# Folded two-layer LoRA kernel: a new column order and finer transfers for the first weight chunks, and an earlier place for half 1's transposes

## The diff under test

The columns of a weight chunk are laid out anew: output block 0, then in B, then output blocks 1 to 4, then in A. Chunks 0 and 1 each come in three transfers (384, 512 and 384 columns); chunks 2 and 3 stay whole. Every chunk is now split in three pieces instead of two (chunk 0 had four). TensorE takes the 256 column products of chunks 0 and 1 ahead of the 384 column ones, and starts on each piece as it is ready. The transposes of half 1, and their high and low parts, move from behind `m_tile(1)` to directly behind u of half 0 in all three lists. The arithmetic and the number of matmuls stay.

```diff
-    SPLITS = ["out01 0", "inA 0", "out234 0", "inB 0", "out 1", "in 1", "out 2", "in 2", "out 3", "in 3",
-              "route", "x0", "x1", "B"]
+    SPLITS = ["out0_inB 0", "out 0", "inA 0", "out0_inB 1", "out 1", "inA 1", "out0_inB 2", "out 2", "inA 2",
+              "out0_inB 3", "out 3", "inA 3", "route", "x0", "x1", "B"]
...
-        AT_IN_A = 2 * P
-        AT_OUT_2 = AT_IN_A + 384
-        AT_IN_B = AT_OUT_2 + 3 * P
+        AT_OUT_1 = P + WB
+        AT_IN_A = AT_OUT_1 + KC * P
...
+        C_IN_B, C_IN_A = slice(P, AT_OUT_1), slice(AT_IN_A, 2 * W)
+        C_OUT0_INB, C_OUT = slice(0, AT_OUT_1), slice(AT_OUT_1, AT_IN_A)
...
-            sp.dma_start(fold_f[:, 0, C_OUT01], w_fold[0][:, C_OUT01]).then_inc(out01_in, 16)
-            sp.dma_start(fold_f[:, 0, C_IN_A], w_fold[0][:, C_IN_A]).then_inc(inA_in, 16)
-            sp.dma_start(fold_f[:, 0, C_OUT234], w_fold[0][:, C_OUT234]).then_inc(out234_in, 16)
-            sp.dma_start(fold_f[:, 0, C_IN_B], w_fold[0][:, C_IN_B]).then_inc(inB_in, 16)
-            for k in range(1, KC):
+            for k in range(2):
+                sp.dma_start(fold_f[:, k, C_OUT0_INB], w_fold[k][:, C_OUT0_INB]).then_inc(out0_inB_in[k], 16)
+                sp.dma_start(fold_f[:, k, C_OUT], w_fold[k][:, C_OUT]).then_inc(out_in[k], 16)
+                sp.dma_start(fold_f[:, k, C_IN_A], w_fold[k][:, C_IN_A]).then_inc(inA_in[k], 16)
+            for k in range(2, KC):
                 sp.dma_start(fold_f[:, k, :], w_fold[k]).then_inc(fold_in[k], 16)
...
             gated_high(0)
             square_z(0)
             u_high(0)
+            gated_high(1)
             square_z(1)
             square_z(2)
             square_m(0)
             square_z(3)
             square_m(1)
-            gated_high(1)
             square_m(2)
...
             gated_low(0)
             add_bias(0)
             u_low(0)
+            gated_low(1)
             add_bias(1)
             add_bias(2)
             finish(0)
             add_bias(3)
             finish(1)
-            gated_low(1)
             finish(2)
...
+            def fold_chunk_B_first(k):
+                pe.wait_ge(hi_done, split_no(f"out0_inB {k}"))
+                fold_B(k, 0, HI, HI)
+                pe.wait_ge(lo_done, split_no(f"out0_inB {k}"))
+                fold_B(k, 0, HI, LO)
+                fold_B(k, 0, LO, HI)
+                pe.wait_ge(hi_done, split_no(f"out {k}"))
+                for b in range(1, FC):
+                    fold_B(k, b, HI, HI)
+                    fold_B(k, b, HI, LO)
+                pe.wait_ge(lo_done, split_no(f"out {k}"))
+                for b in range(1, FC):
+                    fold_B(k, b, LO, HI)
+                pe.wait_ge(hi_done, split_no(f"inA {k}"))
                 for b in range(FC):
-                    for i, j in PRODUCTS:
-                        fold_B(0, b, i, j)
+                    fold_A(k, b, HI, HI)
+                    fold_A(k, b, LO, HI)
+                pe.wait_ge(lo_done, split_no(f"inA {k}"))
+                for b in range(FC):
+                    fold_A(k, b, HI, LO)
...
-            fold_first_chunk()
-            for k in range(1, KC):
+            for k in range(2):
+                fold_chunk_B_first(k)
+            for k in range(2, KC):
                 fold_chunk(k)
...
             u_half(0)
+            transpose_gated(1)
             z_of_gated(1)
             z_of_gated(2)
             m_tile(0)
             z_of_x(3)
             z_of_gated(3)
             m_tile(1)
-            transpose_gated(1)
             m_tile(2)
```

More of the change, by code:

```diff
@@ L131, in lora_ffn_kernel @@
         ps = ctx.enter_context(nc.psum_tensor("ps", [P, 8, 512], F32))
[L133 to L137, removed]
+        out0_inB_in = [sem(f"out0_inB_in{k}") for k in range(2)]
+        out_in = [sem(f"out_in{k}") for k in range(2)]
+        inA_in = [sem(f"inA_in{k}") for k in range(2)]
+        fold_in = {k: sem(f"fold_in{k}") for k in range(2, KC)}
         route_landed = sem("route_landed")
@@ L179, in lora_ffn_kernel @@
         block = ctx.enter_context(nc.Block())
-        AT_IN_A = 2 * P
-        AT_OUT_2 = AT_IN_A + 384
-        AT_IN_B = AT_OUT_2 + 3 * P
+        AT_OUT_1 = P + WB
+        AT_IN_A = AT_OUT_1 + KC * P
         def out_cols(b):
-            at = b * P if b < 2 else AT_OUT_2 + (b - 2) * P
+            at = 0 if b == 0 else AT_OUT_1 + (b - 1) * P
             return slice(at, at + P)
-        C_OUT01, C_IN_A = slice(0, AT_IN_A), slice(AT_IN_A, AT_OUT_2)
-        C_OUT234, C_IN_B = slice(AT_OUT_2, AT_IN_B), slice(AT_IN_B, 2 * W)
-        C_FIRST, C_SECOND = slice(0, AT_OUT_2), slice(AT_OUT_2, 2 * W)
+        C_IN_B, C_IN_A = slice(P, AT_OUT_1), slice(AT_IN_A, 2 * W)
+        C_OUT0_INB, C_OUT = slice(0, AT_OUT_1), slice(AT_OUT_1, AT_IN_A)
         @block.sync
         def _(sp):
-            sp.dma_start(fold_f[:, 0, C_OUT01], w_fold[0][:, C_OUT01]).then_inc(out01_in, 16)
-            sp.dma_start(fold_f[:, 0, C_IN_A], w_fold[0][:, C_IN_A]).then_inc(inA_in, 16)
-            sp.dma_start(fold_f[:, 0, C_OUT234], w_fold[0][:, C_OUT234]).then_inc(out234_in, 16)
-            sp.dma_start(fold_f[:, 0, C_IN_B], w_fold[0][:, C_IN_B]).then_inc(inB_in, 16)
-            for k in range(1, KC):
+            for k in range(2):
[3 more added lines that the diff above has]
+            for k in range(2, KC):
                 sp.dma_start(fold_f[:, k, :], w_fold[k]).then_inc(fold_in[k], 16)
@@ L282, in square_m @@
                 act.activation(norm[:, t, :], norm2[:, t, :], ACT.Sqrt).then_inc(norm_done, 1)
[L284 to L287, removed]
-            for k in range(1, KC):
-                for cols in (C_FIRST, C_SECOND):
-                    split_hi(fold[:, k, HI, cols], fold_f[:, k, cols], fold_in[k])
+            for k in range(KC):
+                split_hi(fold[:, k, HI, C_OUT0_INB], fold_f[:, k, C_OUT0_INB], out0_inB_in[k] if k < 2 else fold_in[k])
+                split_hi(fold[:, k, HI, C_OUT], fold_f[:, k, C_OUT], out_in[k] if k < 2 else fold_in[k])
+                split_hi(fold[:, k, HI, C_IN_A], fold_f[:, k, C_IN_A], inA_in[k] if k < 2 else fold_in[k])
             act.wait_ge(route_landed, 16)
@@ L425, in finish @@
                                              op0=ALU.mult, op1=ALU.add).then_inc(out_done, 1)
[L427 to L432, removed]
+            for k in range(KC):
+                for name, cols in ((f"out0_inB {k}", C_OUT0_INB), (f"out {k}", C_OUT), (f"inA {k}", C_IN_A)):
                     split_lo(name, fold[:, k, LO, cols], fold_f[:, k, cols], fold[:, k, HI, cols])
@@ L494, in fold_B @@
                     mm.then_inc(M_summed, 1)
[L496 to L507, removed]
-                    for i, j in PRODUCTS:
-                        fold_A(0, b, i, j)
-                pe.wait_ge(lo_done, split_no("inB 0"))
-                for b in range(FC):
-                    for i, j in PRODUCTS:
-                        fold_B(0, b, i, j)
+            def fold_chunk_B_first(k):
[12 more added lines that the diff above has]
+                pe.wait_ge(hi_done, split_no(f"inA {k}"))
+                for b in range(FC):
+                    fold_A(k, b, HI, HI)
[3 more added lines that the diff above has]
+                    fold_A(k, b, HI, LO)
             def fold_chunk(k):
-                pe.wait_ge(lo_done, split_no(f"in {k}"))
+                pe.wait_ge(lo_done, split_no(f"inA {k}"))
                 for b in range(FC):
@@ L655 @@
     w_in = np.concatenate([V.T, C.transpose(1, 0, 2).reshape(O, E * R)], axis=1)
-    w_fold = np.concatenate([w_out[:, :2 * P], w_in[:, :384], w_out[:, 2 * P:], w_in[:, 384:]],
-                            axis=1).reshape(KC, P, -1)
+    w_fold = np.concatenate([w_out[:, :P], w_in[:, 384:], w_out[:, P:], w_in[:, :384]], axis=1).reshape(KC, P, -1)
     a_route = np.concatenate([A.reshape(E * R, D).T, Wr.T], axis=1).reshape(KC, P, -1).transpose(1, 0, 2).reshape(P, -1)
```

## The computation

```python
# first layer: base product plus LoRA of the two best of 8 experts (rank 16)
base = einsum('btd,od->bto', x, W)
logits = einsum('btd,ed->bte', x, Wr) + 5.0 * one_hot(language_ids)
topw, topi = top_k(logits, 2);  gates = scatter(softmax(topw), topi)
h = einsum('btd,erd->bter', x, A)
y = base + 2.0 * einsum('bter,bte,eor->bto', h, gates, B)
# second layer
z = einsum('bsd,od->bso', y, W2) + b
u = einsum('bsd,edr->ebsr', y, A2)
m = einsum('ebsr,ero,e->bso', u, B2, p_scores)
gamma = minimum(0.5 * norm(z) / (norm(m) + 1e-6), 1.0)
out = x + z + gamma * m
```

## Where the time went without the edit

| | |
|---|---|
| time, median of 3 runs | 82.54 us (80.95 to 83.73) |
| the profiled execution's own time | 80.51 us |
| its span | 78.7 us |
| mean granted TensorE clock | 0.983 |
| TensorE matmul busy | 70.4 us (89%) |
| weight load busy | 59.4 us (76%) |
| VectorE busy | 43.3 us (55%) |
| ScalarE busy | 33.6 us (43%) |
| GpSimd busy | 11.6 us (15%) |

### One profiled run, no edit

One profiled execution on the slowest core, in us unless ns is written; L12 is line 12 of the kernel. 1 busy time (PEld: TensorE's weight loads), 2 busy tenths in 40 slices (PEclk: granted clock), 3 DMA queues, 4 the chain that ended last, 5 costly groups with the idle time before them and its releaser, 6 DMA issues.

```text
span 78.7 us, 1055 instructions
## 1 busy us (share of the span) xinstructions
PE 70.4 (89%) x374; PEld 59.4 (76%) x374; DVE 43.3 (55%) x119; ACT 33.6 (43%) x73; POOL 11.6 (15%) x15
## 2 busy tenths in 40 slices
PE   6999679999999999999999999996899999999300
PEld 2279579999999999888888778873688888888000
DVE  0252599279999068999030260637916332719860
ACT  6441885779983022240003359267072016091400
POOL 4000000000000000000006057060060015060530
PEclk9999999999999999999999999999999999999985
DMA  0989999999970000000000000030330300110603
GB/s 16 290 222 390 381 432 437 403 289 347 393 272 16 0 0 0 4 8 0 0 0 0 0 0 0 0 133 0 137 133 0 133 8 0 59 74 35 231 0 133
DMA packets 4085, 9.80 MB, mean 124 GB/s; under 512 B 368, under 2 KB 1136, under 8 KB 3824
## 3 DMA queue, kind: packets, MB, share of 16 engines
q1 hardware_dynamic: 4080, 9.73, 33.8%
HBM read 7.63 MB, written 2.10 MB: 124 GB/s over the span
## 4 chain that ended last, share of the span: by engine, by line
PE 59%; DVE 9%; issue 9%; DMA 7%; ACT 6%; POOLq 2%; SPq 2%; POOL 2%; DVEq 1%; ACTq 0%
PE ps L552 21%; PE ps L483 10%; PE ps L581 9%; PE ps L531 7%; PE ps L491 7%; DMA fold_f<-w_fold 7%; PE ps L534 3%; DVE z_b L412 3%; POOLq L75 2%; ACT fold_f L271 2%; DVE fold L337 2%; PE ps L595 2%; DVE x_out L423 2%; POOL x_out L232 2%; ACT fold_f L278 1%
## 5 line engine op out<-in xcount | busy, mean ns | idle before, releaser
L552 PE MATMUL ps<-M,x 128*128 128x512 f32 x96 | 23.3, 392 | 0.0
L552 PEld LDWEIGHTS ps<-M,x 128*128 128x128 f32 x96 | 17.9, 188 | 3.7
L232 POOL TENSOR_TENSOR x_out<-x_out,z_b 128x512 f32<-128x512 f32 x8 | 10.8, 1353 | 63.3 <-DVE z_b L412 63.3
L483 PE MATMUL ps<-fold 128*128 128x384 f32 x60 | 11.5, 341 | 1.2 <-DVE fold L337 1.2
L271 ACT ACTIVATE fold_f<-z_b 128x512 f32<-128x512 f32 x7 | 4.4, 632 | 18.4 <-DVE z_b L412 18.3
L483 PEld LDWEIGHTS ps<-fold 128*128 128x128 f32 x60 | 10.2, 189 | 2.4 <-DVE fold L337 1.7
L337 DVE TENSOR_TENSOR fold<-fold_f,fold 128x640 fp32r<-128x640 f32 (+2 forms) x10 | 6.6, 690 | 6.7 <-ACT fold L238 6.6
L412 DVE TENSOR_TENSOR z_b<-ps,bias_b 128x512 f32<-128x512 f32 x8 | 5.4, 685 | 5.6 <-PE ps L552 5.6
L238 ACT ACTIVATE fold<-fold_f 128x640 fp32r<-128x640 f32 (+2 forms) x10 | 6.0, 627 | 4.4 <-DMA fold_f<-w_fold 4.3
L491 PE MATMUL ps<-fold 128*128 128x256 f32 x60 | 7.8, 282 | 0.0
L491 PEld LDWEIGHTS ps<-fold 128*128 128x128 f32 x60 | 7.6, 190 | 0.0
(11 more groups left out here) (55 smaller groups left out, 66.2 us busy)
## 6 DMA issues: line engine op xcount, KB each, us to landing
x_f<-x SPq DMA_DIRECT2D x2, 1024.0 KB, 10.5
x_out<-x_tok SPq DMA_DIRECT2D x2, 1024.0 KB, 16.1
fold_f<-w_fold SPq DMA_DIRECT2D x3, 640.0 KB, 6.4
out<-x_out SPq DMA_DIRECT2D x7, 256.0 KB, 2.0
fold_f<-w_fold SPq DMA_DIRECT2D x2, 192.0 KB, 2.5
route_f<-route_in SPq DMA_DIRECT2D x1, 288.0 KB, 7.7
fold_f<-w_fold SPq DMA_DIRECT2D x2, 128.0 KB, 2.9
B_f<-ffn_B SPq DMA_DIRECT2D x1, 256.0 KB, 11.4
```

What stands on the lines that cost most here:

```text
L232: pool.tensor_tensor(x_out[:, t, :], x_out[:, t, :], z_b[:, t % 3, :], ALU.add).then_inc(xz_done, 1)
L483: mm = pe.matmul(ps[:, a_bank(b), 0:384], fold[:, k, i, out_cols(b)], fold[:, k, j, C_IN_A], start=first, stop=last, skip_group_check=True)
L552: return pe.matmul(ps[:, Z_BANKS[t % 3], :], lhs, M[:, k, j, 0:O], start=(k == 0 and (i, j) == PRODUCTS[0]), stop=(k == KC and (i, j) == P ...
```

## A guess before measuring

TensorE, busy 89% of the span, was taken to bound the kernel. 82.5 - 1.5 (fold) - 1.0 (half 1) = 80.0 us, range 78.4 to 81.9.

## On the chip

Change in run time: -3.5%.

| | before | after |
|---|---|---|
| time, median | 81.88 us (80.95 to 83.73, 4 runs) | 78.31 us (78.02 to 78.39, 4 runs) |
| ratio | | 0.9651, 95% interval 0.9600 to 0.9703 |
| the profiled execution's own time | 80.51 us | 78.02 us |
| its span | 78.7 us | 76.2 us |
| TensorE matmul busy | 70.4 us (89%) | 69.9 us (92%) |

The kernel got faster by 3.5%. The ratio is of undisturbed runs, and two of the four of the kernel before, 82.54 and 83.73 us, were disturbed, so the medians show more than the change gave. By the ratio the change saves 2.8 us of 81.1 us (2.4 to 3.3); between the two profiled executions the span shrank by 2.5 us. These rows of the timeline after show its head (start, length, engine, line, operation, idle before); they answer to the earlier trace rows.

A forecast was written before the change was run, and what follows sets the result against it.

The forecast's parts named there:

- 1.5 us in the fold: Fold, chunks 0 and 1: 2.0 us lost over four ideal chunks, 0.3 to 0.5 us of waits kept; gain 1.5 us.
- half 1: the wait of 1.03 us goes: Half 1: TensorE's wait for the gated transposes' low part disappears, the transposes' own time stays; gain 1.0 us.
- sooner data can't start the fold earlier: Fold start: warm-up products run to 4.34 us and the fold begins at 4.18 us, so no gain from earlier data.
- 0.3 to 0.5 us of small waits in chunk 0: Chunk 0 of the fold: TensorE still has small waits totalling 0.3 to 0.5 us after the change.
- nothing at chunk 1, its wait goes: Chunk 1 of the fold: TensorE's 1.22 us wait for low parts disappears, the late transfer being covered by 256 column products.
- perhaps 0.1 us is lost at M's low parts: After the fold: VectorE begins M's low parts at 21.50 us, fold ends near 22.2 us; perhaps 0.1 us lost.
- The way to slower that was named: Added cuts delay transfers, x lands 2.7 us late, logits 1 us later, half 1's wait moves: 83.5 us; slower 0.05.

## Afterwards

### Why the prediction was right in direction, and where its terms were off

The prediction said 2.5 us saved, 80.0 us, as the sum of 1.5 us in the fold and 1.0 us at half 1; the 0.1 us that it feared for at the start of M's low parts isn't in its sum. The kernel takes 0.9651 (0.9600 to 0.9703) of the time of the one before, 2.8 us less by that ratio; the medians are 78.31 us and 81.88 us. Both places gave time, as forecast. The sum held (2.47 us between the two traces), the terms did not: each was off by about 0.7 us, in opposite directions, so that the sum came out right is luck.

**The main cause.** TensorE is the bound, and two waits on its stream went away. The larger share is the earlier place of half 1's transposes. From the start of u of half 0 to the start of u of half 1 the kernel before took 16.45 us and the one after 14.77 us; with the transposes moved alone it was 14.77 us, with the weight change alone 16.45 us. So 1.68 of the 2.47 us come from there, whatever the head does. The rest, 0.79 us in this pair, is the weight change: z of tile 0 starts at 30.29 us instead of 31.10. This part varies from one execution to the next. z of tile 0 began at 31.10 and 31.87 us in two executions of the old weight order and at 30.29, 30.40 and 30.74 us in three of the new one. By itself the weight change gave a ratio of 0.9857 (0.9736 to 0.9979), which is 1.2 us (0.2 to 2.1) of 81.1 us, and that with the 1.68 us is about the 2.8 us of the timed runs.

**Step "half 1: the wait of 1.03 us goes" was mis-sized: 1.68 us.** Two terms were missing. The wait cost more than its label: z of x for tile 4 has 12 products, which take 2.72 us from start to start elsewhere (50.41 to 53.13 us after), but its z with gated h began 3.94 us later before (51.52 to 55.46), 1.22 us too late, and the next product group lost another 0.13 us while the pipe filled again. That makes the 1.35 us that the kernel with the transposes behind m of tile 0 saved (16.45 to 15.10 us). The idle label counts from the modelled end of the last product (51.52 + 2.91 = 54.43 us, 1.03 us before 55.46), and in a stream that never stops the next start comes before that end (53.13 us, where 50.41 + 2.88 is 53.29). And the transposes' place right behind u of half 0 gave 0.33 us more: TensorE had waited 0.48 us (a weight load, so it doesn't stand in PE's own row of waits) for u's low part ahead of m of tile 0, and the transposes, 0.44 us on the chain of work, now fill that time. The prediction had looked at the extra time the transposes take there and not at the hole they fill.

**Step "sooner data can't start the fold earlier" was wrong, by 0.40 us in our favour.** The fold began at 3.78 us instead of 4.18. The first product before had waited for its data: its weight load has 0.74 us of idle time, ended by ScalarE's high part, and in another execution of the old order, with later data, the fold began at 4.76 us. In six executions of the new order it began at 3.78 to 3.82 us. The 4.34 us at which the row of the warm-up products ends is a modelled end that overlaps the next group.

**Step "0.3 to 0.5 us of small waits in chunk 0" was mis-sized: 1.05 us.** From the first product of chunk 0 to the first of chunk 1 it took 5.44 us (3.78 to 9.22) where 4.39 us of work lie. ScalarE waited 1.32 us for the 384 columns of in A and began on them at 5.94 us. This eats the earlier start and more. The time lost before was also read too high: the prediction counted 4.66 us for chunk 1, from 10.29 us in the timeline to 14.95 us in the chain, but the timeline has chunk 2 begin at 14.79 us, so chunk 1 took 4.50 us, and the fold before lost 1.84 us over four ideal chunks and not 2.0. The fold after loses 1.06 us. With the 0.40 us of the earlier start that is 1.18 us, and chunk 3 begins 1.18 us sooner instead of 1.5.

**Step "nothing at chunk 1, its wait goes" held** in every execution that has the three transfers. Two things stand behind it. With the 256 column products first and three splits, the time from the start of ScalarE's work on chunk 1 to chunk 2's first product was 5.55 us, against 6.88 us before, in an execution that had chunk 1 in one transfer and all else as after. And the pieces seem to guard against a late landing. With chunk 1 in one transfer, one execution had the data at 7.8 us and lost nothing; another, on another chip, had it at 9.1 us and started chunk 3 at 19.08 us, where four executions with the pieces have 18.00 to 18.48 us. Its four timed executions gave a ratio of 0.9772 (0.9729 to 0.9814), against 0.9651 with the pieces, which is close to what 1.68 us at half 1 give alone (0.979). What makes the landing of the 640 KB move between 7.8 and 9.1 us the runs don't show, nor whether the same delay would have met three transfers.

**Step "perhaps 0.1 us is lost at M's low parts" was mis-sized: 0.37 us.** From chunk 3 to z of tile 0 the kernel before took 11.92 us, the one after 12.29 us. VectorE's list of x, x, ffn_B and M runs 7.26 us behind x's first copy, before (14.23 to 21.50, rounded) and after (14.69 to 21.95), and x landed 0.46 us later, while the fold ended earlier. With ffn_B's low part taken behind M's the stretch was 11.91 us, so the loss is this wait and nothing else. That x landed later isn't shown to come from the change: in two executions of the old transfers ScalarE began on x at 14.23 and 15.06 us. The wait depends on the execution too. In one with the transposes behind m of tile 0, where the fold ended at 22.87 us, it was gone (11.92 us); in the one with the weight change alone it was largest (12.44 us).

**The way to slower that was named** (the added cuts hold the transfers up, x lands 2.7 us late, the logits begin 1 us later) didn't come about: x landed 0.46 us later and the logits began 0.93 us earlier.

**The base.** 80.0 us was worked out from a median of 82.54 us, where the ratio compares with 81.1 us (executions of 80.95 and 81.21 us). From that base the same 2.5 us would have given 78.6 us. The measured 78.31 us lies just below the stated 78.4 us, mostly for this reason; the other 0.3 us are what the timed runs saved beyond 2.5 us.

### What to carry to other kernels

- On the engine that sets the end, measure a wait by the distance between the starts of the groups on both sides of it, with and without the wait, and not by the idle label: here 1.03 us labelled was 1.35 us. Look at the weight loads' waits too.
- An engine with no free time gains twice when independent work is put where it waits for another engine, once for the hole filled and once for the result that is then ready early.
- When one engine gets earlier, look for the next engine whose list started from a transfer, since that list doesn't move; and time a variant whose gain hangs on a landing more than once, and on more than one chip, before you believe it.

### What the runs showed of the hardware

- The landing of the early weights varies between executions. ScalarE's start on the whole 640 KB of chunk 1 was at 7.91 us before, at 8.68 us with the same weight code and the transposes moved, and at 7.81 and 9.14 us in two executions of one kernel on two chips. The first 192 KB of the new order were much steadier: ScalarE started on them between 3.13 and 3.25 us in all six executions that have that order.
- The granted clock is shown as 1.00 in every stretch from 0 to 40 us, yet the pace of TensorE was half in the first products of two executions. With the transposes behind m of tile 0, weight loads of the 256 column products started 0.21 us apart up to 6.43 us and 0.12 us apart later, in after 0.12 us apart from 4.67 us on. The rows of that execution, start and length, show it as 15 products in 3.45 us where after has 2.58:

```profile
3.79 3.45 PE L481 MATMUL ps<-fold 128*128 128x256 f32 x15
7.07 2.79 PE L473 MATMUL ps<-fold 128*128 128x384 f32 x15
```

  256 columns in 0.213 us is the lower of the two clock levels, 1.2 GHz. TensorE had been busy without a longer gap since 0.77 us in both. In the slower execution with chunk 1 in one transfer, weight loads started 0.21 us apart up to 5.63 us. That isn't why it was slow: its chunk 0 would have ended at about 9.35 us (an estimate, 6.75 us and the 2.60 us of 15 such products), and the first columns of chunk 1 were split only at 9.66 us. What made the pace change later in one than in the other the runs don't show. Chunk 0's 384 column products began at 7.07 us there, though their first data were split at about 6.15 us. The Trainium skill, page "TensorE: Matmul & The Clock Gate", section "Wait — 56ns, not 53.3ns?", gives start to start N columns divided by 1.2 GHz for a cold array, and N divided by 2.4 GHz plus about 2.5 ns for a warm one. By that rule 256 columns are 213 and 109 ns; the cold figure agrees with the trace. The warm one is shorter than the 119 ns that later 256 column products have, each with a weight load of its own (15 in 1.79 us), and here the measurement decides.
